# A graph layer in split fp32: x kept in a ring of six pairs, the residual added in the output tensor, deeper rings for the adjacency units

## The diff under test

x no longer stays in SBUF as a whole: it is in a ring of six pairs of tiles, a pair's load waiting for the h of the pair six before. In the room that this frees there are eight raw slots and five rounded ones. The input rows are copied from x to out in the chip's memory four units after a block is weighed, and the accumulating transfer adds `own` onto out there; the stores from x_sb and their waits go, but for the last block's. The first unit of block 4 waits for the product of block 0 alone, and the products of blocks 2, 3 and 4 are taken three, one and two units later. VectorE takes unit 2's low part ahead of the third pair's statistics and the second pair's low part of h.

```diff
--- before.py
+++ after.py
@@ -13,8 +13,9 @@
 LN_EPS = 1e-5
 DEG_EPS = 1e-5
 
-RAW = 6
-RING = 4
+RAW = 8
+RING = 5
+XR = 6
 UJ = 2
 UI = 4
 WARM = 10
@@ -37,6 +38,7 @@
     first_unit_of = [min(s for s in range(S) if order[s][0] == q) for q in range(Q)]
     last_unit = [max(s for s in range(S) if order[s][0] == q) for q in range(Q)]
     PAIRS = T // 2
+    LAST = (T - UI) % (2 * XR)
 
     by_dma = [(0, 0), (0, 1), (0, 3), (0, 5), (0, 7), (1, 0), (0, 9), (0, 11)] + [(1, u) for u in (1, 2, 4, 6, 8, 10)]
 
@@ -57,7 +59,7 @@
     square_at = [(31, 32), (45, 49)] + [(o - 10, o - 9) for o in own_at[2:]]
     move_at = [33, 50] + [o - 8 for o in own_at[2:]]
 
-    product_at = [32, 46, 63, 75, 86] + [last_unit[q] + 3 for q in range(5, Q)]
+    product_at = [32, 46, 66, 76, 88] + [last_unit[q] + 3 for q in range(5, Q)]
 
 
     fold_at = [31, 34, 52] + [last_unit[q] + 1 for q in range(3, Q - 1)]
@@ -83,7 +85,7 @@
         def sem(name):
             return ctx.enter_context(nc.semaphore(name))
 
-        x_sb = sb("x_sb", [P, T, F])
+        x_sb = sb("x_sb", [P, 2 * XR, F])
         h_hi = sb("h_hi", [P, T, F], F32R)
         h_lo = sb("h_lo", [P, T, F], F32R)
         adj_raw = sb("adj_raw", [P, RAW, UJ, R])
@@ -175,9 +177,10 @@
         s_joined = sem("rows_joined")
         s_relu = sem("relu_ready")
         s_final = sem("rows_final")
-        s_above = sem("x_added_to_last_own_rows")
+        s_lifted = sem("x_added_to_last_own_rows")
         s_seed = [sem(f"last_rows_seeded_by_{e}") for e in ("scalar", "vector")]
         s_tail = [sem(f"last_rows_final{b}") for b in range(UI)]
+        s_placed = sem("x_placed_in_out")
         s_out = sem("out_stored")
 
         MAIN = [[6, 7] if q == 2 else [2 * (q % 2), 2 * (q % 2) + 1] for q in range(Q)]
@@ -194,7 +197,10 @@
         @block.sync
         def _(sp):
             def load_x(p):
-                sp.dma_start(x_sb[:, 2 * p:2 * p + 2, :], x[:, 2 * p:2 * p + 2, :]).then_inc(s_x[p], 16)
+                at = 2 * p % (2 * XR)
+                if p >= XR:
+                    sp.wait_ge(*((s_h0, 2) if p == XR else (s_h, p - XR)))
+                sp.dma_start(x_sb[:, at:at + 2, :], x[:, 2 * p:2 * p + 2, :]).then_inc(s_x[p], 16)
 
             def load_unit(s):
                 q, u = order[s]
@@ -209,10 +215,9 @@
                         sp.wait_ge(s_add, vector_added[old])
                 sp.dma_start(adj_raw[:, s % RAW, :, :], adj[q, u, :, :, :]).then_inc(s_raw[s % RAW], 16)
 
-            def store_rows(q):
+            def place_x(q):
                 rows = slice(q * UI, (q + 1) * UI)
-                sp.wait_ge(s_final, 16 * q + 16)
-                sp.dma_start(out[:, rows, :], x_sb[:, rows, :]).then_inc(s_out, 16)
+                sp.dma_start(out[:, rows, :], x[:, rows, :]).then_inc(s_placed, 16)
 
             sp.dma_start(x_sb[:, 0, :], x[:, 0, :]).then_inc(s_x[0], 16)
             for s in range(S):
@@ -229,13 +234,15 @@
                     sp.dma_start(b_raw[:, 0, :], bn.broadcast_to([P, F])).then_inc(s_b, 16)
                     sp.dma_start(b_raw[:, 1, :], bs.broadcast_to([P, F])).then_inc(s_b, 16)
                 for q in range(Q - 1):
-                    if s == min(weigh_at[q] + 13, S - 1):
-                        store_rows(q)
+                    if s == weigh_at[q] + 4:
+                        place_x(q)
             for b in (0, 2):
                 row = slice((Q - 1) * UI + b, (Q - 1) * UI + b + 1)
                 sp.wait_ge(s_tail[b], 1)
-                sp.dma_start(out[:, row, :], x_sb[:, row, :]).then_inc(s_out, 16)
-            sp.wait_ge(s_out, 16 * (Q - 1 + UI))
+                sp.dma_start(out[:, row, :], x_sb[:, LAST + b:LAST + b + 1, :]).then_inc(s_out, 16)
+            sp.wait_ge(s_placed, 16 * (Q - 1))
+            sp.wait_ge(s_final, 16 * (Q - 1))
+            sp.wait_ge(s_out, 16 * UI)
 
         @block.gpsimd
         def _(pool):
@@ -289,7 +296,8 @@
             def add_x(q):
                 rows = slice(q * UI, (q + 1) * UI)
                 pool.wait_ge(s_relu, q + 1)
-                pool.dma_start(x_sb[:, rows, :], own[:, :, :], accum_op=ALU.add).then_inc(s_final, 16)
+                pool.wait_ge(s_placed, 16 * q + 16)
+                pool.dma_start(out[:, rows, :], own[:, :, :], accum_op=ALU.add).then_inc(s_final, 16)
 
             for n, value in enumerate((LN_EPS, -0.5, -1.0)):
                 nc.gpsimd.memset(consts[:, n, :], value).then_inc(s_consts, 1)
@@ -325,7 +333,7 @@
                 nc.scalar.activation(adj_hi[:, s % RING, :, :], adj_raw[:, s % RAW, :, :], ACT.Copy).then_inc(s_hi, 1)
 
             def normalise(t, slot):
-                return nc.scalar.activation(slot, x_sb[:, t, :], ACT.Relu, bias=shift[:, t:t + 1], scale=rstd[:, t:t + 1])
+                return nc.scalar.activation(slot, x_sb[:, t % (2 * XR), :], ACT.Relu, bias=shift[:, t:t + 1], scale=rstd[:, t:t + 1])
 
             def make_h(p):
 
@@ -413,7 +421,7 @@
                         gather_quarters(q)
                     if s == spread_at[q]:
                         spread_columns(q)
-            act.wait_ge(s_above, 1)
+            act.wait_ge(s_lifted, 1)
             act.wait_ge(s_deg, Q + 2)
             act.wait_ge(s_owned, Q)
             for t in (0, 1):
@@ -423,13 +431,13 @@
             for b in (1, 3):
                 row = slice((Q - 1) * UI + b, (Q - 1) * UI + b + 1)
                 act.wait_ge(s_tail[b], 1)
-                nc.scalar.dma_start(out[:, row, :], x_sb[:, row, :]).then_inc(s_out, 16)
+                nc.scalar.dma_start(out[:, row, :], x_sb[:, LAST + b:LAST + b + 1, :]).then_inc(s_out, 16)
 
         @block.vector
         def _(dve):
             def statistics(tiles, need):
                 for t in tiles:
-                    last = nc.vector.bn_stats(stats[:, t, :], x_sb[:, t, :])
+                    last = nc.vector.bn_stats(stats[:, t, :], x_sb[:, t % (2 * XR), :])
                 last.then_inc(s_stats, 1)
                 dve.wait_ge(s_stats, need)
                 for t in tiles:
@@ -630,12 +638,12 @@
             split_h(0)
             first_offsets(slice(2, 4), 3)
             split_unit(1)
+            split_unit(2)
             pair_statistics(2)
             first_variances(slice(4, 6), 4)
             split_h(1)
-            split_unit(2)
+            pair_statistics(3)
             first_offsets(slice(4, 6), 4)
-            pair_statistics(3)
             first_variances(slice(6, 8), 5)
             for s in range(3, S):
                 if s <= T and order[s][0] == 0 and order[s][1] >= 2:
@@ -684,16 +692,16 @@
             flip_sums(Q - 1)
             sum_runs(Q - 1)
             dve.wait_ge(s_owned, Q)
-            nc.vector.tensor_tensor(own[:, :, :], own[:, :, :], x_sb[:, (Q - 1) * UI:, :], ALU.add).then_inc(s_above, 1)
+            nc.vector.tensor_tensor(own[:, :, :], own[:, :, :], x_sb[:, LAST:LAST + UI, :], ALU.add).then_inc(s_lifted, 1)
             last_degrees()
-            dve.wait_ge(s_above, 1)
+            dve.wait_ge(s_lifted, 1)
             for t in (2, 3):
                 seeded = nc.vector.tensor_scalar(banks[:, TAIL[t], 0:F], own[:, t, :], deg[:, 0, t:t + 1], None, ALU.mult)
             seeded.then_inc(s_seed[1], 1)
             product_low(Q - 1)
             dve.wait_ge(s_rdeg, Q)
             for t in range(UI):
-                row = (Q - 1) * UI + t
+                row = LAST + t
                 dve.wait_ge(s_weighed, 2 * (Q - 1) + t + 1)
                 nc.vector.scalar_tensor_tensor(out=x_sb[:, row, :], in0=banks[:, TAIL[t], 0:F], scalar=deg[:, 1, t:t + 1],
                                                in1=x_sb[:, row, :], op0=ALU.mult, op1=ALU.max).then_inc(s_tail[t], 1)
@@ -715,7 +723,7 @@
                 q, u = order[s]
                 r = s % RING
                 if u == 0 and q >= 3:
-                    pe.wait_ge(s_plo, 2 * (q - 1))
+                    pe.wait_ge(s_plo, 2 if q == 4 else 2 * (q - 1))
                 for stage, (m, part) in enumerate(((h_hi, adj_hi), (h_lo, adj_hi), (h_hi, adj_lo))):
                     if stage == 0:
                         pe.wait_ge(s_hi, s)
```

## The program it belongs to

```python
def reference(x, adj, W_neigh, b_neigh, W_self, b_self):
    h = jnp.maximum(_layernorm(x, axis=-1), 0.0)
    deg = jnp.sum(adj, axis=1, keepdims=True) + 1e-05
    h_neigh = (adj / deg) @ h
    out = h_neigh @ W_neigh.T + b_neigh + h @ W_self.T + b_self
    return x + jax.nn.relu(out)
```

## Baseline

| what | value |
|---|---|
| median of 3 runs | 407.58 us (407.36 to 408.05) |
| the profiled execution | 407.84 us, span 406.0 us |
| TensorE matmuls | busy 401.2 us, 99% |
| VectorE | busy 357.2 us, 88% |
| ScalarE | busy 267.3 us, 66% |
| transfers | 96.57 MB, mean 238 GB/s |
| rows onto x_sb, 7 accumulating transfers | 512 KB each, 7.2 us to landing |
| rows stored, 7 transfers | 512 KB each, 3.0 us to landing |

### Profiler output for the unedited kernel

The page is one execution under the profiler, slowest core; times in us unless marked ns, Lnnn a source line. Parts: engine busy times, 40 slices in busy tenths (PEclk is TensorE's granted clock), DMA queues, the critical chain, the costliest instruction groups (busy, mean ns, idle before and its releaser), DMA issues.

```text
span 406.0 us, 5678 instructions
## 1 busy us (share of the span) xinstructions
PE 401.2 (99%) x1928; PEld 336.5 (83%) x1928; DVE 357.2 (88%) x476; ACT 267.3 (66%) x384; POOL 79.6 (20%) x106
## 2 busy tenths in 40 slices
PE   8999999999999999999999999999999999999997
PEld 5788888887888888888788888888888888888886
DVE  5899999999999799994699997699969897769993
ACT  3976676646963469562975986495886585389511
POOL 3587774801000101010010010001000100000000
PEclk9999999999999999999999999999999999999999
DMA  8999999987988699996579887867896797845221
GB/s 295 402 303 362 301 293 294 259 262 190 256 233 257 178 259 247 363 295 158 175 207 293 222 239 188 335 165 184 220 356 210 155 311 238 251 161 188 77 80 52
DMA packets 28796, 96.57 MB, mean 238 GB/s; under 512 B 3168, under 2 KB 4704, under 8 KB 28768
## 3 DMA queue, kind: packets, MB, share of 16 engines
q1 hardware_dynamic: 22720, 75.64, 52.7%
q0 software_dynamic: 5472, 19.93, 25.4%
q10 hardware_dynamic: 576, 0.66, 0.5%
HBM read 88.34 MB, written 4.19 MB: 228 GB/s over the span
## 4 chain that ended last, share of the span: by engine, by line
PE 95%; DMA 2%; DVE 1%; SPq 1%; issue 0%; ACT 0%; DVEq 0%; ACTq 0%
PE banks L732 78%; PE banks L784 6%; PE banks L803 5%; DMA x_sb<-x_in 2%; PE banks L748 1%; PE banks L750 1%; PE banks L749 1%; PE banks L764 0%; PE banks L765 0%; PE banks L766 0%; SPq L210 0%; DVE x_sb L698 0%; PE banks L817 0%; DVE adj_lo L475 0%; ACT adj_hi L325 0%
## 5 line engine op out<-in xcount | busy, mean ns | idle before, releaser
L475 DVE TENSOR_TENSOR adj_lo<-adj_raw,adj_hi 128x1024 fp32r<-128x1024 f32 x127 | 153.8, 1213 | 22.4 <-ACT adj_hi L325 21.9
L325 ACT ACTIVATE adj_hi<-adj_raw 128x1024 fp32r<-128x1024 f32 x127 | 134.0, 1059 | 39.8 <-PE banks L732 30.6
L732 PE MATMUL banks<-adj_hi,h_hi 128*128 128x512 f32 x472 | 126.9, 390 | 0.6 <-ACT adj_hi L325 0.6
L732 PE MATMUL banks<-adj_lo,h_hi 128*128 128x512 f32 x472 | 126.3, 389 | 0.2 <-DVE adj_lo L475 0.2
L732 PE MATMUL banks<-adj_hi,h_lo 128*128 128x512 f32 x472 | 126.3, 389 | 0.0
L491 DVE TENSOR_TENSOR total<-total,adj_raw 128x1024 f32<-128x1024 f32 x89 | 108.1, 1214 | 0.0
L732 PEld LDWEIGHTS banks<-adj_lo,h_hi 128*128 128x128 f32 x472 | 88.4, 188 | 19.1 <-DVE adj_lo L475 0.8
L732 PEld LDWEIGHTS banks<-adj_hi,h_lo 128*128 128x128 f32 x472 | 88.6, 188 | 18.7
L732 PEld LDWEIGHTS banks<-adj_hi,h_hi 128*128 128x128 f32 x472 | 87.5, 188 | 19.3 <-ACT adj_hi L325 1.1
L355 ACT ACTIVATE ht<-shared 32x512 fp32r<-32x512 f32 x128 | 80.7, 630 | 31.2 <-DVE shared L552 16.9
L273 POOL DMA_DIRECT2D total<-adj_in x12 | 10.3, 860 | 113.5 <-PE banks L732 104.8
(11 more groups left out here) (84 smaller groups left out, 326.9 us busy)
## 6 DMA issues: line engine op xcount, KB each, us to landing
adj_raw<-adj_in SPq DMA_DIRECT2D x128, 512.0 KB, 5.5
total<-adj_in POOLq DMA_DIRECT2D x17, 512.0 KB, 7.2
shared<-adj_in POOLq DMA_DIRECT2D x14, 512.0 KB, 8.1
x_sb<-x_in SPq DMA_DIRECT2D x14, 256.0 KB, 6.8
x_sb<-shared POOLq DMA_DIRECT2D x7, 512.0 KB, 7.2
rows_out<-x_sb SPq DMA_DIRECT2D x7, 512.0 KB, 3.0
x_sb<-x_in ACTq DMA_DIRECT2D x1, 256.0 KB, 5.8
shared<-w_neigh SPq DMA_DIRECT2D x1, 256.0 KB, 4.8
```

What stands on the lines that cost most here:

```text
L325: nc.scalar.activation(adj_hi[:, s % RING, :, :], adj_raw[:, s % RAW, :, :], ACT.Copy).then_inc(s_hi, 1)
L475: nc.vector.tensor_tensor(adj_lo[:, r, :, :], adj_raw[:, s % RAW, :, :], adj_hi[:, r, :, :].bitcast(F32), ALU.subtract).then_inc(s_lo, 1)
L732: done = nc.tensor.matmul(banks[:, MAIN[q][k], :], m[:, j, k * P:(k + 1) * P], part[:, r, a, :], start=(j == 0 and stage == 0), stop=False)
```

## A guess before measuring

The prediction took TensorE to bound the kernel nearly everywhere, busy 401.2 of 406.0 us. Gains of 0.39 us at unit 2 and 0.8 us at block 4 sum to 1.2 us: 407.58 - 1.2 = 406.4 us, range 405.7 to 407.8 us.

## Timing with the edit

New time over old: 0.9972, so close to no change.

The kernel after the change took 406.35 us (median of 11 runs, 406.13 to 406.79), and the kernel before it, timed beside it, 407.65 us (407.14 to 408.2, 11 runs). The ratio is 0.9972, with a 95% interval of 0.9964 to 0.9979: faster by 0.28%. The forecast was 406.4 us. The profiled execution took 406.56 us with a span of 404.8 us, where before it was 406.0.

A forecast was written before the change was run, and what follows sets the result against it.

The forecast's parts named there:

- its few waits: Places where TensorE waits: the third stage of unit 2, 0.39 us, and the start of block 4, 0.8 us.
- the lead at block 4: ScalarE's lead over TensorE near 193 us, to be deepened by five rounded units; part of the 0.8 us expected there.
- this term: Start of block 4: block 2's product three units later, allowed by the dropped wait, removes TensorE's wait; 0.8 us.
- one such late stage: At block 4's start, one late stage behind the slower restart, counted within the 0.8 us; no size of its own.
- Unit 2: Third stage of unit 2: moving its low part ahead on VectorE removes TensorE's wait for it; 0.39 us.
- The other side: Slower addition onto out stalls seven blocks, 0.3 us of TensorE each; ends near 408.5 us; slower by over 0.2%: 0.11.
- Two terms: The gains forecast at unit 2's third stage, 0.39 us, and at the start of block 4, 0.8 us.

## Afterwards

### Why the prediction was right

- **What bounds the kernel.** The prediction said that TensorE bounds it, and that a change off TensorE can only give back its few waits. That held: the 1.36 us between the two traces' last matmuls come from four places where stages of TensorE begin, 0.52 us at unit 2, 0.16 us near 97 us and 1.02 us at block 4, less 0.34 us lost at unit 1.
- **The main cause.** It is the place of block 2's product, taken behind unit 66 and not 63, with block 4 freed from waiting for it. Before, the product was taken one unit behind the weighing of block 1 on TensorE (unit 62), which had to end before `p_hi` could be written again. ScalarE, whose program is in order, stood 7.1 us there, and could make block 4's first high part only afterwards: counted from the weighing's last matmul that part was ready after 3.44 us, while TensorE was free for block 4 after 2.87 us and had to stand. With the products' places and the dropped wait alone the kernel before went from 407.71 to 406.69 us, out of a whole gain of 1.30 us (407.65 to 406.35). With these two undone in the kernel after, ScalarE stood 6.1 us again and the kernel took 407.14 us.
- **What the rings had to do with it.** The prediction let five rounded units deepen the lead at block 4. They were not needed: the step from the weighing's last matmul to block 4 is 3.58 or 3.59 us in the three traces with the old place, with either ring, and 2.87 us in the two with the new place and the dropped wait, with either ring. A deeper ring can't help there, because the next high part stands behind the stop in ScalarE's own program.
- **Its size.** The prediction put this term at 0.8 us, and it was 1.0 us, in the traces and in the run alone. The 0.6 us that the wait row shows is under two thirds of it. The step into block 4 took 0.71 us more than the pace, the stage behind it 0.09 us more, and two later stages of 0.98 and 1.03 us, which have no wait row, 0.07 and 0.13 us more; the prediction counted one such late stage.
- **Unit 2.** The prediction gave 0.39 us for a stall of TensorE that goes when VectorE takes unit 2's low part earlier. In the two traces it was 0.52 us, as the stage behind the stall was slow too (1.03 us against 0.91). With this move alone the kernel before took 407.26 us against 407.71, 0.3 to 0.45 us less by the ratio and by the medians, and the ratio's interval just reaches no change. In the profile of the kernel after, 0.34 us of it went because the second pair of x landed 0.39 us later. That landing varies with the execution, also between kernels with six raw units (5.8, 4.6 and 4.8 us to landing in the three traces of such kernels, and 6.2, 4.7 and 5.6 us with eight), so I don't lay it on the change. The start varies so much that, against the one trace of before, unit 3 begins 0.58, 0.41, 0.18 and 0.02 us earlier in the four traces with the move, and 0.14 us later in the other one without it.
- **What was missed.** The prediction gave the rings no gain away from block 4. Near 97 us TensorE gains 0.16 us in each of the three traces with five rounded and eight raw units, and 0.03 and 0.07 us in the two others with four and six. In the kernel after, VectorE runs 1.35 us ahead of its old place there (a low part at 95.99 us, not 97.34). So about 0.1 us goes with the deeper rings, too little for the clocked times to show. Those three kernels also share the ring of x and the copied rows, and which of these does it was not tried.
- **The other side.** A slower addition onto the output, from which a stall in each of seven blocks was feared, is real (9.2 us to landing, not 7.2), but cost VectorE one wait of 1.2 us and TensorE nothing. The last block's path to the end was nearly the same, 3.15 us before and 3.24 us after from the last matmul to the end of the span.
- **The dropped wait.** It is a condition of the move. With it put back in the kernel after, TensorE stood for block 2's low product and the kernel took 407.37 us, so nearly all of this gain was lost. Dropping it with the product left in its old place was not tried, but the trace of before leaves little to win: that low product ended at 192.26 us, and TensorE was free for block 4 at about 192.89.

The closeness of the number is partly luck. Two terms too small by 0.1 and 0.2 us and one of 0.1 to 0.2 us left out stood against a late start of 0.34 us, so the sum of 1.2 us met the measured 1.3 us more closely than its terms did.

### What to carry to other kernels

When a step of an in-order engine waits for another engine's late work, compare two times, both counted from the late work: when that engine will have the next thing that the bounding engine needs, and when the bounding engine will be free for it. Here they were 3.4 and 2.9 us, and the stop before them could be 4.3 or 7.1 us at the same cost. A deeper ring didn't help, since the missing part stood behind the wait in program order, while a place three units later did. Ask first what really needs the step's result, since a wait wider than the data needs can forbid the better place. To size a stall, take the start-to-start steps of the bounding engine around it and subtract the steady pace, because the wait row alone gave 0.6 of 1.0 us.

### What the runs showed of the hardware

- A stage of four 128x512 products that begins after a stall of TensorE took 0.99 to 1.03 us to the next stage, not 0.91, in the five stalls of 0.2 to 2.1 us that these traces show with a wait row. The step into each of those stalls was also 0.16 us longer than the pace and the idle time shown together (at block 4 before: 0.94 us, against 0.23 and 0.55), because the idle time is counted from the end shown for a product, 0.39 us after its start, and the products of a stream begin 0.23 us apart. So each stop cost 0.24 to 0.28 us beyond its wait row, at a granted clock of 1.0 throughout.
- In the profiles of three kernels each, the median landing of the same 512 KB was 9.2 to 9.4 us when added onto a tensor in the chip's memory and 7.0 to 7.4 us when added onto SBUF, and 6.5 to 8.5 us when copied within memory, where a store from SBUF took 3.0 us.
